# Reworked preparation and norm stages, and attention maxima handled per unit with the split on GpSimd, in a two-layer network kernel

**Trace summary.** How to read it: one execution, slowest core, us unless ns; L and a number is a source line. 1 busy time by engine, 2 the same in 40 slices (tenths; PEclk the granted TensorE clock), 3 DMA queues, 4 the chain that set the end, 5 groups by cost and what they waited for, 6 DMA issues and landing times. The chain is left out here.

```text
span 2985.4 us, 38401 instructions
## 1 busy us (share of the span) xinstructions
PE 2335.0 (78%) x12314; PEld 1093.3 (37%) x12314; DVE 2370.5 (79%) x5400; ACT 1557.6 (52%) x2292; POOL 1418.5 (48%) x1028
## 2 busy tenths in 40 slices
PE   3688888862997378988988988784788888844995
PEld 1123232241886123333333333232122323343884
DVE  7689988643876669999999999939688999454875
ACT  3166766720664166656656656423267677712663
POOL 3222231145344158998988998934111111154443
PEclk8589999965999589999999999996599999956997
DMA  2323232103674135555555554511100000004774
GB/s 62 101 80 127 96 122 104 40 22 143 196 231 161 41 136 178 182 179 181 180 178 180 179 179 177 183 43 45 48 19 25 21 27 19 2 33 151 230 235 152
DMA packets 127109, 349.91 MB, mean 117 GB/s; under 512 B 33536, under 2 KB 42944, under 8 KB 120000
## 3 DMA queue, kind: packets, MB, share of 16 engines
q1 hardware_dynamic: 115904, 324.53, 32.1%
q0 software_dynamic: 9984, 20.99, 1.9%
q10 hardware_dynamic: 1024, 1.97, 0.2%
HBM read 284.24 MB, written 63.18 MB: 116 GB/s over the span
## 5 line engine op out<-in xcount | busy, mean ns | idle before, releaser
L1706 POOL TENSOR_TENSOR ms_hc<-ms_hs,ms_Cs 128x1024 f32<-128x1024 f32 x256 | 619.9, 2440 | 65.0 <-DVE ms_hs L1672 32.5
L1424 PE MATMUL ms_psY<-ms_hc,identf 128*128 128x512 f32 x1024 | 510.7, 623 | 30.5 <-POOL ms_hc L1706 29.9
L1672 DVE TENSOR_TENSOR_SCAN ms_hs<-ms_dA,ms_psB 128x1024 f32<-128x1024 f32 x208 | 475.5, 2286 | 8.2 <-ACT ms_dA L1588 1.0
L617 ACT ACTIVATE f0c_probs<-f0c_ps 128x512 f32<-128x512 f32 x576 | 311.1, 600 | 181.1 <-PE f0c_ps L528 178.2
L617 ACT ACTIVATE f1c_probs<-f1c_ps 128x512 f32<-128x512 f32 x576 | 311.1, 600 | 163.7 <-PE f1c_ps L528 160.6
L1588 ACT ACTIVATE ms_dA<-ms_delta,ms_negA 128x1024 f32<-128x1024 f32 x208 | 235.1, 1142 | 125.9 <-DVE ms_hs L1672 125.8
L1424 PEld LDWEIGHTS ms_psY<-ms_hc,identf 128*128 128x128 f32 x1024 | 195.1, 196 | 238.8 <-issue 148.6
L435 POOL TENSOR_SCALAR_AFFINE_SELECT f1c_probs<-f1c_probs 128x512 f32<-128x512 f32 x128 | 78.9, 634 | 409.5 <-ACT f1c_probs L617 409.5
L1666 DVE TENSOR_TENSOR ms_psB<-ms_psB,ms_du 128x1024 f32<-128x1024 f32 x208 | 252.1, 1212 | 4.7 <-PE ms_psB L1414 3.7
L435 POOL TENSOR_SCALAR_AFFINE_SELECT f0c_probs<-f0c_probs 128x512 f32<-128x512 f32 x128 | 78.9, 634 | 369.7 <-ACT f0c_probs L617 369.7
L511 PE MATMUL f0c_ps<-f_KS,f_QS 48*128 48x512 bf16 (+3 forms) x768 | 221.7, 366 | 19.0 <-PEq L1853 14.1
(11 more groups left out here) (417 smaller groups left out, 4602.9 us busy)
## 6 DMA issues: line engine op xcount, KB each, us to landing
ms_Cs<-c_rows SPq DMA_DIRECT2D x256, 512.0 KB, 4.2
f_experts<-expert_parts SPq DMA_DIRECT2D x46, 1536.0 KB, 6.9
ms_Bs<-c_rows SPq DMA_DIRECT2D x48, 512.0 KB, 3.6
token_rows<-f0c_zero SPq DMA_DIRECT2D x64, 272.0 KB, 2.4
expert_parts<-f0c_parts SPq DMA_DIRECT2D x8, 1536.0 KB, 7.0
f0m_xt<-token_rows SPq DMA_DIRECT2D x23, 272.0 KB
f1m_xt<-token_rows SPq DMA_DIRECT2D x23, 272.0 KB, 2.9
f_QS<-q_parts SPq DMA_DIRECT2D x128, 48.0 KB
```

Source lines behind the costliest of these rows:

```text
L617: act.activation(probs[:, hu, f % 3, 0:w], ps2[n % 3][:, 0:w], ACT.Exp, scale=DK ** -0.5).then_inc(s_ex, 1)
L1424: ins = pe.matmul(psY[:, hf], net.identf[:, :], hc[k % HCR][:, hf], start=(n == 0), stop=(n == NS - 1), skip_group_check=True)
L1672: dve.tensor_tensor_scan(hs[k % HSR][:, way], decay[:, way], fed[:, way], 0.0, ALU.mult, ALU.add).then_inc(s_sc, 1)
L1706: pool.tensor_tensor(hc[k % HCR][:, :], hs[k % HSR][:, :], Cs[k % CR][:, :], ALU.mult).then_inc(s_hc, 1)
```

**Timings so far.**

| quantity | value |
|---|---|
| median of 3 runs | 2983.35 us (2977.56 to 2992.13) |
| the profiled execution | 2987.17 us |
| its span on the core | 2985.4 us |
| mean granted PE clock, share of full speed | 0.875 |
| busy PE, DVE, ACT, POOL | 2335.0, 2370.5, 1557.6, 1418.5 us |

**Computes.**

```python
x = x + 0.5 * ffn(layernorm(x))
x = x + mamba_block(layernorm(x))        # the block begins with a layernorm of its own (ln_g, ln_b)
x = x + 0.5 * ffn(layernorm(x))

def ffn(x):                              # 16 heads in 4 groups, d_k = 8
    h = x + attention(rms_norm(x, norm1_w))
    return h + moe(rms_norm(h, norm2_w)) # 8 experts, top 2
def attention(x):
    xr = rope(x)                         # even/odd columns times cos/sin
    Q, K, V = xr @ Wq, xr @ Wk, xr @ Wv
    attn = softmax(Q K^T / sqrt(8) + causal_mask)
    return (attn @ V) @ Wo
```

**Patch.**

- `attn_prep`: both normalisations are taken from one set of statistics, as a scale and a bias per row. GpSimd makes scales and biases; ScalarE writes the normalised rows (`xn`) and the residual rows (`U`). VectorE no longer writes them, takes no second statistics, and multiplies by tables of cos and sin that hold `norm1_w`. K parts are handled once for two batches, on 64 partitions. The filling of KS and QS moves from ScalarE to GpSimd. Loads of units 0 and 1 are issued after the parts of batch 1 are stored.
- `attn_core`: maxima are joined for the two pairs of a unit: one reduction on VectorE, the four split operations on GpSimd, one turn, one copy, one store and four loads for each unit, the turn at slot 24 of the unit before. The lead is 52 fills instead of 54; the first unit's maxima are turned in it, after fill 40.
- `mamba_norm`: the same scheme of one set of statistics, with ScalarE for the normalised rows and one VectorE pass that updates X.
- `attn_out`/`moe`: the first five token loads are issued at the end of `attn_out`; the result is stored by batch at the end of the last `moe`, and the phase `store` is gone.

```diff
         def _(dve):
             ch = Chain(dve, s_chain)
-            tiles = lambda t, b: t[:, b * TB:(b + 1) * TB, :]
 
             def x_stats(b):
-                norm_stats(dve, ch, lambda i: net.X[:, b * TB + i, :], stats[:, 0], mv[:, 0])
-                dve.tensor_scalar(var[:, 0, :], mv[:, 0, :, 1], LN_EPS, None, ALU.add).then_inc(s_var, 1)
-
-            def layernorm(b):
-
-                dve.wait_ge(s_pow, 2 * b + 1)
-                for i in range(TB):
-                    ins = dve.tensor_scalar(net.U[:, b * TB + i, :], net.X[:, b * TB + i, :], mv[:, 0, i, 0:1],
-                                            rstd[:, 0, i:i + 1], ALU.subtract, ALU.mult)
-                ch.link(ins)
-                norm_stats(dve, ch, lambda i: net.U[:, b * TB + i, :], stats[:, 1], mv[:, 1])
-                ch.link(dve.tensor_tensor(msq[:, :], mv[:, 1, :, 0], mv[:, 1, :, 0], ALU.mult))
-                dve.scalar_tensor_tensor(var[:, 1, :], msq[:, :], RMS_EPS, mv[:, 1, :, 1],
-                                         ALU.add, ALU.add).then_inc(s_var, 1)
+                k = b % 2
+                norm_stats(dve, ch, lambda i: net.X[:, b * TB + i, :], stats, mv)
+                if b >= 2:
+                    dve.wait_ge(s_pow, b - 1)
+                dve.tensor_scalar(var[:, k, 0, :], mv[:, :, 1], LN_EPS, None, ALU.add)
+                dve.tensor_scalar(var[:, k, 1, :], mv[:, :, 1], 1.0 + RMS_EPS, RMS_EPS * LN_EPS, ALU.mult, ALU.add)
+                dve.tensor_scalar(negm[:, k, :], mv[:, :, 0], -1.0, None, ALU.mult).then_inc(s_var, 1)
+
+            def tables():
+
+                dve.wait_ge(s_rot, 32)
+                w = net.w["norm1_w"][:, :].rearrange("p (o n) -> p o n", o=1)
+                for j, (n, par) in enumerate((("cos", 0), ("sin", 1), ("sin", 0), ("cos", 1))):
+                    ins = dve.tensor_tensor(tab[:, j, :, :], net.w[n][:, :, :], w[:, :, par::2].to_broadcast([P, TB, half]), ALU.mult)
+                ins.then_inc(s_tab, 1)
...
             def rope(b):
-                dve.wait_ge(s_pow, 2 * b + 2)
-                for i in range(TB):
-                    ins = dve.scalar_tensor_tensor(y[:, i, :], net.U[:, b * TB + i, :], rstd[:, 1, i:i + 1],
-                                                   net.w["norm1_w"][:, :], ALU.mult, ALU.mult)
-                ins.then_inc(s_y, 1)
-                dve.wait_ge(s_y, b + 1)
-                dve.wait_ge(s_rot, 32)
-
-                cos, sin = net.w["cos"][:, :, :], net.w["sin"][:, :, :]
-                dve.tensor_tensor(ra[:, :, 0:half], y[:, :, 0::2], cos, ALU.mult)
-                dve.tensor_tensor(rb[:, :, 0:half], y[:, :, 1::2], sin, ALU.mult)
-                ch.link(dve.tensor_tensor(ra[:, :, half:D], y[:, :, 0::2], sin, ALU.mult))
+                y = xn[:, b % 2, :, :]
+                dve.wait_ge(s_xn, b + 1)
+                dve.wait_ge(s_tab, 1)
+                dve.tensor_tensor(ra[:, :, 0:half], y[:, :, 0::2], tab[:, 0, :, :], ALU.mult)
+                dve.tensor_tensor(rb[:, :, 0:half], y[:, :, 1::2], tab[:, 1, :, :], ALU.mult)
+                ch.link(dve.tensor_tensor(ra[:, :, half:D], y[:, :, 0::2], tab[:, 2, :, :], ALU.mult))
...
             x_stats(0)
-            layernorm(0)
+            tables()
             for b in range(NB):
                 if b + 1 < NB:
                     x_stats(b + 1)
                 rope(b)
                 if b:
                     rest(b - 1)
-                if b + 1 < NB:
-                    layernorm(b + 1)
             rest(NB - 1)
...
+            def scales(b):
+
+                k = b % 2
+                pool.wait_ge(s_var, b + 1)
+                if b >= 2:
+                    pool.wait_ge(s_u, b - 1)
+                half_power = net.mhalf[:, :].rearrange("p (o i) -> p o i", o=1).to_broadcast([P, 2, TB])
+                ch.link(pool.tensor_tensor(scale[:, k, :, :], var[:, k, :, :], half_power, ALU.pow))
+                mean = negm[:, k, :].rearrange("p (o i) -> p o i", o=1).to_broadcast([P, 2, TB])
+                pool.tensor_tensor(bias[:, k, :, :], scale[:, k, :, :], mean, ALU.mult).then_inc(s_pow, 1)
+
+            def product(b):
+                pool.wait_ge(s_xn, b + 1)
+                pool.wait_ge(s_tab, 1)
+                if b:
+                    pool.wait_ge(s_rope, b)
+                pool.tensor_tensor(rb[:, :, half:D], xn[:, b % 2, :, 1::2], tab[:, 3, :, :], ALU.mult).then_inc(s_yr, 1)
 
             def low(b):
-                pool.wait_ge(s_mid, b + 1)
-                pool.tensor_tensor(qp[:, b % 2, 2, :], qr[:, :], qp[:, b % 2, 1, :], ALU.subtract).then_inc(s_lo, 1)
-                pool.tensor_tensor(kp[:, b % 2, 2, :], kr[:, :], kp[:, b % 2, 1, :], ALU.subtract).then_inc(s_lo, 1)
-
-            power(0, 0)
-            power(0, 1)
-            for b in range(NB):
+                h = b // 2
+                pool.wait_ge(s_qm, b + 1)
+                pool.tensor_tensor(qp[:, b % 2, 2, :], qr[:, :], qp[:, b % 2, 1, :], ALU.subtract).then_inc(s_ql, 1)
+                if b % 2:
+                    pool.wait_ge(s_km, h + 1)
+                    pool.tensor_tensor(kp[:, h, 2, :], kr[:, :], kp[:, h, 1, :], ALU.subtract).then_inc(s_kl, 1)
+
+            ones = struct.unpack("<f", bytes((0x80, 0x3F, 0x80, 0x3F)))[0]
+            pool.memset(net.KS[:, :, :].bitcast(F32), ones).then_inc(s_fill, 1)
+            scales(0)
+            pool.memset(net.VA[:, :, :, DK:VW], 1.0).then_inc(s_one, 1)
+            product(0)
+            scales(1)
+            pool.memset(net.QS[:, :, :].bitcast(F32), 0.0).then_inc(s_fill, 1)
+            for b in range(1, NB):
+                product(b)
                 if b + 1 < NB:
-                    power(b + 1, 0)
-                pool.wait_ge(s_y, b + 1)
-                pool.wait_ge(s_rot, 32)
-                pool.tensor_tensor(rb[:, :, half:D], y[:, :, 1::2], net.w["cos"][:, :, :], ALU.mult).then_inc(s_yr, 1)
-                if b == 0:
-                    pool.memset(net.VA[:, :, :, DK:VW], 1.0).then_inc(s_one, 1)
-                else:
-                    low(b - 1)
-                if b + 1 < NB:
-                    power(b + 1, 1)
+                    scales(b + 1)
+                low(b - 1)
...
+            def normed(b):
+                k = b % 2
+                act.wait_ge(s_pow, b + 1)
+                if b >= 2:
+                    act.wait_ge(s_rope, b - 1)
+                    act.wait_ge(s_yr, b - 1)
+                for i in range(TB):
+                    ins = act.activation(xn[:, k, i, :], net.X[:, b * TB + i, :], ACT.Identity,
+                                         bias=bias[:, k, 1, i:i + 1], scale=scale[:, k, 1, i:i + 1])
+                ins.then_inc(s_xn, 1)
+
+            def residual(b):
+                k = b % 2
+                for i in range(TB):
+                    ins = act.activation(net.U[:, b * TB + i, :], net.X[:, b * TB + i, :], ACT.Identity,
+                                         bias=bias[:, k, 0, i:i + 1], scale=scale[:, k, 0, i:i + 1])
+                ins.then_inc(s_u, 1)
...
             for b in range(NB - 1):
-                store_parts(sp, b)
-                if b == 0:
-                    sp.wait_ge(s_st[0], 32)
+                store_q(sp, b)
+                if b == 1:
+                    store_k(sp, 0)
+                    sp.wait_ge(s_sq[0], 16)
+                    sp.wait_ge(s_sk[0], 32)
                     sp.wait_ge(s_fill, 2)
-                if b < AHEAD:
-                    load_unit(sp, net, b)
+                    for u in range(AHEAD):
+                        load_unit(sp, net, u)
             for k in range(2):
-                sp.wait_ge(s_st[k], 32 * (NB // 2))
+                sp.wait_ge(s_sq[k], 16 * (NB // 2))
+                sp.wait_ge(s_sk[k], 32)
...
-    LEAD, PAIR = 3, 2 * len(P1)
-
-    TURN_A, TURN_O, TURN_B, TURN_P = 3, 9, 21, 27
-    ROWS = 3
+    PAIR = 2 * len(P1)
+
+    LEAD, FIRST, TURN_O, TURN_M, TURN_P = 52, 40, 9, 24, 29
+    ROWS, MROWS = 3, 2 * 2 * TB
...
         def rounds():
 
 
             number = {}
-            for J in range(LEAD):
-                for m in range(PAIR):
-                    number["fill", J, m] = len(number)
-                    if J and m == 3:
-                        number["maxima", J - 1] = len(number)
+            for x in range(LEAD):
+                number["fill", x] = len(number)
+                if x == FIRST:
+                    number["maxima", 0] = len(number)
             for u in range(NUNIT + 1):
                 for q in range(SLOTS):
-                    J = 2 * u + LEAD + q // PAIR
-                    if q in (TURN_A, TURN_B) and 2 * u + 2 + (q == TURN_B) < NPAIR:
-                        number["maxima", 2 * u + 2 + (q == TURN_B)] = len(number)
+                    if q == TURN_M and u + 1 < NUNIT:
+                        number["maxima", u + 1] = len(number)
                     if q in (TURN_O, TURN_P) and u:
```

(244 more changed lines are left out.)

179 lines of the change are left out of this document (93 added, 86 removed).

**Effect.** The edit saved 5.1% of the run time.

The changed kernel takes 2830.26 us (median; 2827.82 to 2834.1). Beside it the kernel before took 2980.45 us, so the ratio is 0.9492 with a 95% interval of 0.9461 to 0.9523: faster by 5.1%, about 150 us.

A forecast was written before the change was run, and what follows sets the result against it. The prediction took VectorE to set the core's pace, with PE's 24.37 us a unit capping the gain. Savings of 51 (core), 3 (leads), 36 (preparation), 15 (norm) and 10 us (loads, store) sum to 115, giving 2868 us, range 2832 to 2908.

The forecast's parts named there:

- the leads and first units: Attention core, before the steady units: shorter leads were to give 3 us more.
- VectorE sets the pace: Attention core: VectorE busy 26.02 of 27.70 us a unit; 1.8 us of its work a unit estimated removed.
- the core's term: Attention core: 1.6 us gained a unit, about 51 us over 32 units.
- PE's busy time: Attention core: PE's 24.37 us a unit was said to cap the gain, so 1.6 us a unit was taken.
- The strongest way to a slower kernel: Attention core: joined maxima return 6 us late each unit, costing 192 us, 3060 us in all; chance of slower 0.03.
- the preparation: Preparation before each core: VectorE passes move to ScalarE, 18 us gained a layer, 36 us in all.
- The Mamba norm: Mamba norm: it loses like passes, for a gain of 15 us.
- token loads and the last store: Expert stage and kernel end: token loads ahead of the barrier and the result stored by batch give 10 us.

**Why the prediction was right in direction and outside its range.**

**The main cause.** The kernel became faster since each steady unit of the attention core fell from 27.69 us, or about 30 us when the clock was lost, to 25.42 us. Over the 26 steady units of the two layers (those in which every slot has a fill) that is 94.4 us (755.6 to 661.2). It has two halves of like size. With only the turns moved three slots later in the old kernel, these units took 707.5 us: 48.1 us gained with no work removed, 35.7 of it from clock no longer lost (755.6 less 26 x 27.69) and 12.4 at full clock, where PE's stands of 1.17 and 1.37 us a unit became 0.86 and 0.89 us. The other 46.3 us, 1.78 us a unit, came with fewer operations on VectorE, whose busy time fell from 26.10 to 24.48 us in a unit. At full clock a unit took 27.21 us with the turns late and the maxima handled by pair, 26.18 us with the maxima joined and split on VectorE, and 25.42 us with the split on GpSimd: about 1.0 us for joining and 0.76 us for the move.

The rest of the cores' 111 us is 16 us in the leads and first units (70.8 to 62.5 us and 70.7 to 63.0 us from the core's start to the first copy of psO), where the prediction had 3 us, and 1 us in the last units.

**Right: VectorE sets the pace, and its removed work counts in full.** The prediction put 1.8 us of VectorE work a unit on the joined maxima and their move to GpSimd; against the old kernel with late turns it measured 1.62 us of busy time and 1.78 us of unit. With the split alone put back on VectorE a full-clock unit grew by 0.76 us. The Trainium skill, in "VectorE: DVE Perf Modes", section "The TRN2 errata", says that many small tiles pay a fixed latency each; the traces agree, as a subtraction of the split on 128x16 took 175 ns and one on 128x32 193 ns, so joining two pairs nearly halves the cost.

**Wrong: the core's term, 1.6 us a unit, "about 51 us over 32 units".** It was 3.6 us for each steady unit, and 111 us with leads and last units where 54 us were forecast. The step that failed is the choice of one undisturbed unit (27.70 us, clock 0.99) as the picture of all. 14 of the 26 units before took 29.8 to 31.9 us at clocks of 0.82 to 0.90. PE stood 1.17 or 1.37 us at a turn, the granted clock went from 1.00 to 0.50, and the stretch behind it ran at 1.2 GHz. The prediction saw PE's wait at the turn, but gave it no price of its own and the clock none. The Trainium skill's page "TensorE: Matmul & The Clock Gate", section "A second HAM failure mode: psum-queue depth-cycling", says that short idles of PE between groups of matmuls make the clock swing between its two levels; the traces agree for 28 of the 52 stands at turns in the old kernel's steady units, and the price was 35.7 us.

**Wrong: PE's busy time as the reason for no more than 1.6 us.** The prediction held that PE's 24.37 us, close behind VectorE, capped the gain. That cap leaves room for 3.3 us a unit, and it was not reached: at full clock the unit shrank by 2.27 us, to 25.42 us, with PE busy 24.26 us of it. PE had 3.3 us a unit without work before, 2.5 us of it the two stands at the turns, and has 1.2 us now.

**Right: the maxima come back in time.** The strongest way to a slower kernel was that the joined maxima come back from DRAM 6 us late in each unit. Store issue to load issue took 1.43 us instead of 2.5, and in the trace PE waits for them in no steady unit.

**Wrong: the preparation, 36 us for both layers.** It gave 21.4 us. VectorE's busy time fell by 26 us in the first one (28 forecast), but the engine then stood up to 3.73 us for ScalarE: eight activations take 3.18 us, where the prediction took 2 us, and they come twice a batch. At the end the last-but-one Q parts were stored behind 32 loads of the same queue; with that store put between the loads the two preparations were 3.1 and 3.4 us shorter. How much of the rest is ScalarE's was not measured by a run. So this term was too large by 15 us, and hid part of the miss in the core.

**Nearly right: the rest.** The Mamba norm gave 18.8 us for 15 forecast, and token loads and the last store 11.3 us for 10.

**Which part of the placement matters.** With the joined turn at slot 20 instead of 24 the same work took 2933.11 us, 103 us more: PE stood 2.57 us for GpSimd's split at each unit and lost its clock each time. The 26 steady units then took 747.8 us, 7.8 below the old kernel instead of 94.4. That turn is one slot behind the last fill, where the old kernel's turns were four behind and the changed kernel's is five: so the run shows what the distance is worth to the joined turn, and what the joined work gives at the old distance of four slots was not run.

**Open.** Why one pause costs the clock and another of like length doesn't. All idle times of PE of 0.8 us or more in the 26 steady units, and how often the granted clock was 0.50 within 6 us of their end:

| kernel | stands in a unit | clock at 0.50 behind |
|---|---|---|
| before | 1.17 and 1.37 us | 28 of 52 |
| before, both turns three slots later | 0.86 and 0.89 us | 0 of 52 |
| changed, split put back on VectorE | 0.94 us | 10 of 26 |
| changed, turn straight behind the last fill | 2.57 us | 26 of 26 |
| changed | none | clock 1.00 in every steady unit |

Within one kernel equal stands went both ways: in the kernel before PE also stood 1.37 us at the turn at 2328.74 us, and the granted clock stayed at 1.00 in the 4.5 us behind it. No run here settled what decides it. Shown is that moving turns alone took the loss away in one kernel and brought it to every unit in another.

**What to carry to other kernels.**

Before costing a change from one period of a loop, list all periods with their granted clock; where some are slower at a lower clock, look for the wait of PE ahead of the fall and price it apart from the work. In an engine's fixed order, put an instruction that needs another engine's result a few slots behind that result: here three to four slots were worth 44 and 103 us with no work changed. After taking work from the busiest engine, look at how long the one that gets it takes for the same pass, and at what its queue's order holds back.

**What was not expected of the hardware.**

- An idle of PE of only 1.37 us was followed by a granted clock of 0.50 for 3 us and more. Like stands in the same kernel were followed by no fall in 24 of 52 cases. Of two kernels with the same work, one with stands of 2.57 us had 0.88 to 0.94 in every steady unit and one with none of 0.8 us or more had 1.00 in every one.
- GpSimd made the four split operations on 128x32 in 1.14 us, 0.21 to 0.25 us each, against 0.18 to 0.19 us on VectorE: not far behind for such small tiles. A power of 128x16 took it 3.16 us.
- ScalarE took 3.18 us for eight 128x128 activations with a scale and a bias per row, where VectorE's like pass had taken 2.13 us.
